# A one-core graph layer: first loads reordered and laid out anew, the last block in three pieces with its flag made earlier

## The diff under test

1. `xT` is stored on the host so that each group of 512 columns is contiguous. Group 0 is loaded by ScalarE's queue, group 1 ahead of all chunks by SyncE's queue, group 2 behind two chunks, and from tile 2 on one group more stands ahead of each tile. The epilogue's weights are loaded after tile 1's filtering, and the identity only in the slow path.
2. The last block is in pieces of 512, 256 and 256 rows, the last of which has a PSUM bank of its own, so all its matmuls into the second half have 256 columns instead of 512. In the last tile each projection is issued behind three quarters of the next piece's matmuls. The bias of the last piece is put into PSUM by a matmul of a row of ones.
3. Pieces 0 and 1 are scaled by ScalarE (which also stores them); the last piece is finished by VectorE, which takes over all of the Newton step but the power, and is stored by SyncE's queue.
4. The count and the flag are made ahead of the pieces, and VectorE, GpSimd and SyncE read the flag ahead of their last work.

```diff
-PIECES = ((0, 4), (4, 4))
+PIECES = ((0, 4), (4, 2), (6, 2))
 ...
+        last_acc = psum("last_acc", [P, BANK], F32)
...
+        LAST = len(PIECES) - 1
+        NPIECES = len(PIECES)
+        def piece_accumulator(n):
+            k0, ks = PIECES[n]
+            return last_acc[:, 0:ks * P] if n == LAST else accT[:, 1, k0 // TC, (k0 % TC) * P:(k0 % TC + ks) * P]
...
         @block.sync
         def _(sp):
             def load_xT(q):
-                sp.dma_start(hid[:, q, :], xT[:, q * TC * P:(q + 1) * TC * P]).then_inc(xT_loaded[q], 16)
-
-            def load_chunks(t):
-                for c in range(TC):
-                    sp.dma_start(ring[:, t, c, :], adj_tiles[0, t, :, c, :]).then_inc(
-                        chunk_loaded[t * TC + c], 16)
+                sp.dma_start(hid[:, q, :], xT_tiles[q]).then_inc(xT_loaded[q], 16)
+            def load_chunk(t, c):
+                sp.dma_start(ring[:, t, c, :], adj_tiles[0, t, :, c, :]).then_inc(chunk_loaded[t * TC + c], 16)
...
             sp.dma_start(wp_sb[:, :], w_proj).then_inc(wp_loaded, 16)
-            load_xT(0)
-            load_chunks(0)
             load_xT(1)
+            load_chunk(0, 0)
+            load_chunk(0, 1)
             load_xT(2)
-            load_chunks(1)
+            load_chunk(0, 2)
+            load_chunk(0, 3)
+            load_xT(3)
+            for c in range(TC):
+                load_chunk(1, c)
             for t in range(2, NT):
-                for q in (2 * t - 1, 2 * t):
+                for q in (2 * t, 2 * t + 1):
                     if q < NT:
                         load_xT(q)
...
             load_x(x_rows[NIB - 1], GROUPS)
-
             sp.wait_ge(flag_ready, 1)
-            with sp.If(sp.value_load(select_flag[0:1, 0:1], min_val=0, max_val=1) > 0):
+            chosen = sp.value_load(select_flag[0:1, 0:1], min_val=0, max_val=1)
+            k0, ks = PIECES[LAST]
+            sp.wait_ge(piece_normed, 1)
+            sp.dma_start(out_rows[NIB - 1, :, k0:k0 + ks, :], norm_sb[:, k0:k0 + ks, :]).then_inc(last_stored, 16)
+            with sp.If(chosen > 0):
+                sp.wait_ge(piece_product, NPIECES)
+                sp.wait_ge(paired, NIB * NT)
+                sp.wait_ge(piece_added, NPIECES)
...
+            sp.wait_ge(last_stored, 16)
...
+            pool.wait_ge(flag_ready, 1)
+            chosen = pool.value_load(select_flag[0:1, 0:1], min_val=0, max_val=1)
+            for n, (k0, ks) in enumerate(PIECES[:LAST]):
                 g = slice(k0, k0 + ks)
                 pool.wait_ge(piece_aggregated, n + 1)
+                nc.gpsimd.tensor_tensor(neg_mean[:, g], moments[:, g, 0], pool_const[:, 3, g], ALU.mult)
                 inverse_deviation(pool, moments[:, g, 1], EPILOGUES + n, g, piece_rstd_ready)
-
-            pool.wait_ge(flag_ready, 1)
-            with pool.If(pool.value_load(select_flag[0:1, 0:1], min_val=0, max_val=1) > 0):
+                pool.wait_ge(piece_rstd_ready, n + 1)
+                nc.gpsimd.tensor_tensor(shift[:, g], neg_mean[:, g], rstd[:, g], ALU.mult).then_inc(
+                    piece_shift_ready, 1)
+            k0, ks = PIECES[LAST]
+            g = slice(k0, k0 + ks)
+            pool.wait_ge(last_step, 1)
+            nc.gpsimd.tensor_tensor(rstd0[:, g], var_eps[:, g], pool_const[:, 1, g], ALU.pow).then_inc(last_power, 1)
+            with pool.If(chosen > 0):
+                pool.wait_ge(piece_normed, 1)
+                pool.wait_ge(piece_stored, 16 * LAST)
...
+                        else:
+                            for dst, src in ((wg_sb[:, :], w_gcn), (bias_g[:, :], b_gcn.partition_broadcast(P))):
+                                act.dma_start(dst, src).then_inc(epilogue_weights_loaded, 16)
...
+            act.dma_start(hid[:, 0, :], xT_tiles[0]).then_inc(xT_loaded[0], 16)
             act.dma_start(bias_p[:, :], b_proj.partition_broadcast(P)).then_inc(bias_p_loaded, 16)
-            for dst, src in ((wg_sb[:, :], w_gcn), (bias_g[:, :], b_gcn.partition_broadcast(P)),
-                             (ident[:, :], identity)):
-                act.dma_start(dst, src).then_inc(epilogue_weights_loaded, 16)
...
                 act.wait_ge(piece_product, n + 1)
-                i0, i1 = k0 * P, (k0 + ks) * P
-                nc.scalar.copy(aggT[:, i0:i1], accT[:, 1, :, :].rearrange("p a i -> p (a i)")[:, i0:i1]).then_inc(
-                    piece_copied, 1)
-            for n, (k0, ks) in enumerate(PIECES):
-                act.wait_ge(piece_normed, n + 1)
+                nc.scalar.copy(aggT[:, k0 * P:(k0 + ks) * P], piece_accumulator(n)).then_inc(piece_copied, 1)
+            act.wait_ge(stored, 16 * EPILOGUES)
+            for n, (k0, ks) in enumerate(PIECES[:LAST]):
+                act.wait_ge(piece_shift_ready, n + 1)
+                for k in range(k0, k0 + ks):
+                    last = nc.scalar.activation(norm_sb[:, k, :], y_sb[:, k, :], ACT.Identity,
+                                                bias=shift[:, k:k + 1], scale=rstd[:, k:k + 1])
+                last.then_inc(piece_scaled, 1)
+                act.wait_ge(piece_scaled, n + 1)
                 act.dma_start(out_rows[last_b, :, k0:k0 + ks, :], norm_sb[:, k0:k0 + ks, :]).then_inc(
                     piece_stored, 16)
-            act.wait_ge(stored, 16 * EPILOGUES)
-            act.wait_ge(piece_stored, 16 * len(PIECES))
             act.wait_ge(flag_ready, 1)
             with act.If(act.value_load(select_flag[0:1, 0:1], min_val=0, max_val=1) > 0):
+                act.dma_start(ident[:, :], identity).then_inc(ident_loaded, 16)
+                act.wait_ge(piece_stored, 16 * LAST)
+                act.wait_ge(last_stored, 16)
...
+            act.wait_ge(piece_stored, 16 * LAST)
...
+            dve.wait_ge(counted, NIB)
+            nc.vector.reduce_max(bound[:, 0:1], counts[:, 0:ROWT], AX_X).then_inc(flag_step, 1)
+            dve.wait_ge(flag_step, 1)
+            nc.vector.tensor_scalar(above[:, :], bound[:, 0:1], TOPK / 2, None, ALU.is_gt).then_inc(flag_step, 1)
+            dve.wait_ge(rows_above, 1)
+            nc.vector.tensor_scalar(select_flag[:, :], counts[:, ROWT:ROWT + 1], 0.5, None,
+                                    ALU.is_gt).then_inc(flag_ready, 1)
+            dve.wait_ge(flag_ready, 1)
+            chosen = dve.value_load(select_flag[0:1, 0:1], min_val=0, max_val=1)
             dve.wait_ge(x_loaded, 16 * NIB)
             dve.wait_ge(normed, EPILOGUES)
             for n, (k0, ks) in enumerate(PIECES):
                 ys, xs = y_sb[:, k0:k0 + ks, :], x_sb[:, k0:k0 + ks, :]
+                projection = turned[:, n % 2, 0:ks * D].rearrange("p (k d) -> p k d", d=D)
                 dve.wait_ge(piece_projected, n + 1)
-                nc.vector.tensor_tensor(
-                    ys, turned[:, n, 0:ks * D].rearrange("p (k d) -> p k d", d=D),
-                    bias_g[:, :].unsqueeze(1).broadcast_to([P, ks, D]), ALU.add).then_inc(piece_biased, 1)
-                dve.wait_ge(piece_biased, n + 1)
-                nc.vector.scalar_tensor_tensor(out=ys, in0=ys, scalar=0.0, in1=xs, op0=ALU.max,
+                if n < LAST:
+                    nc.vector.tensor_tensor(ys, projection, bias_g[:, :].unsqueeze(1).broadcast_to([P, ks, D]),
+                                            ALU.add).then_inc(piece_biased, 1)
+                    dve.wait_ge(piece_biased, n + 1)
+                    projection = ys
+                nc.vector.scalar_tensor_tensor(out=ys, in0=projection, scalar=0.0, in1=xs, op0=ALU.max,
                                                op1=ALU.add).then_inc(piece_added, 1)
                 dve.wait_ge(piece_added, n + 1)
                 for k in range(k0, k0 + ks):
                 for k in range(k0, k0 + ks):
                     last = nc.vector.bn_aggr(moments[:, k, :], bn[:, k, :])
                 last.then_inc(piece_aggregated, 1)
+            k0, ks = PIECES[LAST]
+            g = slice(k0, k0 + ks)
+            dve.wait_ge(piece_aggregated, NPIECES)
+            nc.vector.tensor_scalar(var_eps[:, g], moments[:, g, 1], EPS, None, ALU.add).then_inc(last_step, 1)
+            nc.vector.tensor_scalar(half_var[:, g], moments[:, g, 1], EPS, -0.5, ALU.add,
+                                    ALU.mult).then_inc(last_step, 1)
+            dve.wait_ge(last_power, 1)
+            dve.wait_ge(last_step, 2)
+            nc.vector.tensor_tensor(newton[:, 0, g], rstd0[:, g], rstd0[:, g], ALU.mult).then_inc(last_step, 1)
+            dve.wait_ge(last_step, 3)
+            nc.vector.tensor_tensor(newton[:, 1, g], newton[:, 0, g], half_var[:, g], ALU.mult).then_inc(last_step, 1)
+            dve.wait_ge(last_step, 4)
+            nc.vector.scalar_tensor_tensor(out=rstd[:, g], in0=newton[:, 1, g], scalar=1.5, in1=rstd0[:, g],
+                                           op0=ALU.add, op1=ALU.mult).then_inc(last_step, 1)
             dve.wait_ge(stored, 16 * EPILOGUES)
-            for n, (k0, ks) in enumerate(PIECES):
```

(118 more changed lines are left out.)

## What the kernel has to compute

```python
sim = jnp.tanh(adj * adj)
filt = sim * (adj > 0)
vals, idx = jax.lax.top_k(filt, 350)          # keep the 350 largest of a row
new_adj = zeros_like(filt).at[rows, idx].set(where(keep, vals, 0.0))
h2 = jnp.tanh(x @ W_proj + b_proj)
feat = jax.nn.relu(new_adj @ (h2 @ W_gcn) + b_gcn)
out = _layernorm(x + feat)
```

## Where the time went without the edit

| | before |
|---|---|
| median of 3 runs | 940.85 us |
| the profiled execution's own time | 941.03 us |
| its span | 939.2 us |
| TensorE matmul busy | 914.3 us (97%), 2369 instructions |
| VectorE busy | 842.6 us (90%) |
| ScalarE busy | 811.3 us (86%) |
| GpSimd busy | 186.8 us (20%) |
| HBM traffic | 300 GB/s over the span |
| share of TensorE in the chain that ended last | 97% |

### One profiled run, no edit

The page is one execution under the profiler, slowest core; times in us unless marked ns, Lnnn a source line. Parts: engine busy times, 40 slices in busy tenths (PEclk is TensorE's granted clock), DMA queues, the critical chain, the costliest instruction groups (busy, mean ns, idle before and its releaser), DMA issues.

```text
span 939.2 us, 6127 instructions
## 1 busy us (share of the span) xinstructions
PE 914.3 (97%) x2369; PEld 422.6 (45%) x2369; DVE 842.6 (90%) x443; ACT 811.3 (86%) x311; POOL 186.8 (20%) x86
## 2 busy tenths in 40 slices
PE   5999999999999999999999999999999999999994
PEld 3554444444444444444444444444444444444442
DVE  4799999999999999989998999989999899998943
ACT  4899979989898998979899798988989799897940
POOL 0000000082002900046000740009100190004601
PEclk9999999999999999999999999999999999999997
DMA  8999988879887898878988799887988789887300
GB/s 331 418 424 429 363 315 306 313 274 336 329 289 288 315 330 322 297 275 326 336 306 314 269 325 344 288 318 285 328 323 301 273 313 343 310 317 269 112 22 24
DMA packets 39008, 281.77 MB, mean 300 GB/s; under 512 B 2753, under 2 KB 19777, under 8 KB 22849
## 3 DMA queue, kind: packets, MB, share of 16 engines
q1 hardware_dynamic: 30064, 276.90, 79.3%
q10 hardware_dynamic: 8912, 4.46, 1.6%
HBM read 277.15 MB, written 4.19 MB: 300 GB/s over the span
## 4 chain that ended last, share of the span: by engine, by line
PE 97%; DMA 1%; POOL 0%; DVE 0%; SPq 0%; issue 0%; DVEq 0%
PE accT L628 93%; PE turned L657 1%; DMA hid<-xT 1%; PE accT L610 1%; PE turned L610 1%; PE accT L640 1%; SPq L238 0%; POOL rstd L210 0%; PE counts L650 0%; DVE norm_sb L533 0%; PE turned L666 0%; DVE bn L523 0%; DVE y_sb L515 0%; DVE y_sb L519 0%; POOL var_eps L208 0%
## 5 line engine op out<-in xcount | busy, mean ns | idle before, releaser
L628 PE MATMUL accT<-ring,hid 128*128 128x512 f32 x2032 | 877.5, 593 | 0.0
L628 PEld LDWEIGHTS accT<-ring,hid 128*128 128x128 f32 x2032 | 384.9, 190 | 476.3 <-issue 475.8
L327 ACT ACTIVATE ring<-ring 128x4096 f32<-128x4096 f32 x126 | 452.1, 3615 | 3.4 <-DVE ring L410 0.7
L324 ACT ACTIVATE ring<-ring 128x4096 f32<-128x4096 f32 x88 | 317.8, 3611 | 79.2 <-DVE ring L422 76.0
L439 DVE SCALAR_TENSOR_TENSOR pair_mark<-ring 128x4096 bf16<-128x4096 f32 x56 | 247.6, 4421 | 39.1 <-issue 29.1
L422 DVE TENSOR_SCALAR ring<-ring 128x4096 f32<-128x4096 f32 x88 | 198.6, 2284 | 7.4 <-DMA ring<-adj_tiles 7.4
L410 DVE SCALAR_TENSOR_TENSOR ring<-ring 128x4096 f32<-128x4096 f32 (+1 forms) x46 | 176.8, 3863 | 0.1
L224 POOL TENSOR_TENSOR neg_mean<-moments,pool_const 128x8 f32<-128x8 f32 x7 | 15.1, 2154 | 699.3 <-DVE moments L477 699.3
L444 DVE TENSOR_TENSOR marks<-marks,pair_mark 128x4096 bf16<-128x4096 bf16 x56 | 128.3, 2292 | 1.9
L210 POOL TENSOR_TENSOR rstd<-var_eps,pool_const 128x8 f32<-128x8 f32 (+1 forms) x9 | 41.9, 4660 | 0.7
L439 DVE SCALAR_TENSOR_TENSOR marks<-ring 128x4096 bf16<-128x4096 f32 x8 | 35.3, 4417 | 0.0
(11 more groups left out here) (38 smaller groups left out, 163.9 us busy)
## 6 DMA issues: line engine op xcount, KB each, us to landing
ring<-adj_tiles SPq DMA_DIRECT2D x126, 2048.0 KB, 7.8
hid<-xT SPq DMA_DIRECT2D x16, 256.0 KB, 19.0
ring<-adj_tiles SPq DMA_DIRECT2D x8, 512.0 KB, 9.2
x_sb<-x SPq DMA_DIRECT2D x8, 512.0 KB, 9.0
out<-norm_sb ACTq DMA_DIRECT2D x7, 512.0 KB, 8.9
out<-norm_sb ACTq DMA_DIRECT2D x2, 256.0 KB, 2.3
wp_sb<-w_proj SPq DMA_DIRECT2D x1, 64.0 KB, 2.9
bias_p<-b_proj ACTq DMA_DIRECT2D x1, 64.0 KB, 4.1
```

The lines of the kernel that those rows point to most:

```text
L324: nc.scalar.activation(ring[:, t % R, :, :], ring[:, t % R, :, :], ACT.Square).then_inc(act_squared, 1)
L327: nc.scalar.activation(ring[:, t % R, :, :], ring[:, t % R, :, :], ACT.Tanh).then_inc(filtered, 1)
L628: last = nc.tensor.matmul(accT[:, parity, a, :], hid[:, t, c * D:(c + 1) * D], ring[:, t % R, c, a * BANK:(a + 1) * BANK], start=(t == 0 a ...
```

## A guess before measuring

The prediction took TensorE to bound the kernel, so that only head and tail could move: 940.85 - 0.5 (head) - 0.2 (pieces) - 1.5 (flag, store) + 0.2 (matmuls) = 938.85 us; predicted 938.8 us, 936.8 to 941.0 in 8 of 10 cases.

## Timing with the edit

The edit hardly moved the run time (-0.22%).

| | before | after |
|---|---|---|
| median of 7 runs each | 940.85 us | 939.17 us |
| lowest to highest | 940.59 to 941.26 | 937.50 to 939.42 |
| span of the profiled execution | 939.2 us | 937.3 us |
| TensorE busy, its records | 914.3 us, 2369 | 916.8 us, 2499 |

The medians differ by 1.7 us (0.18%). The ratio is taken of the means: 0.9978, 95% interval 0.9969 to 0.9987, which is 2.1 us. So the change is faster, clear of the noise. The seven runs fall into two groups: five lie at 939.12 to 939.42 us with a mean granted clock of 0.992 to 0.994, two at 937.50 and 937.77 us with 0.996.

The account below looks back on a forecast made before the run.

Parts of the forecast that it names:

- The head: At the kernel's start: new load order removes TensorE's idle time and tile 2 starts earlier, about 0.5 us saved.
- the strongest way to the other side: Before tile 2: TensorE idles 3 us or more, its clock falls; with visible weight loads 4 us; slower 0.12.
- The pieces: In the tail: first piece's statistics start earlier, GpSimd still has three in a row; last scaling 0.2 us earlier.
- The flag and the smaller store: At the program's end: reading the flag ahead and storing half as much takes about 1.5 us off.
- Matmuls of 256 columns: In the last block: shorter matmuls add 128 instruction records, counted as 0.2 us lost.

## Looking back

### Why the prediction was right in its sum and wrong in two of its terms

The kernel became faster because the flag, on which all engines branch, is made and read ahead of the last block's pieces and no longer behind them: this alone took the kernel before from 941.23 to 938.13 us. The reordered first loads gave 1.4 to 1.8 us of it back.

The prediction was 938.8 us by four terms; 939.17 us was measured, inside its range of 936.8 to 941.0 us. Two terms were far off, by some 2 us and by 1.6 us, and nearly cancelled: that the sum came out so close is luck. The gain is 0.18% by the medians and 0.22% by the means, and so lies right at the 0.2% at which the prediction parted "faster" (0.52) from "the same" (0.36).

**The head: predicted 0.5 us saved, measured 1.4 to 1.8 us lost.** The prediction was that the new order takes away an idle time of TensorE at the start and that tile 2 (the third tile of the matrix) then starts 0.5 us earlier. Right was that the idle time for the second group of xT would shrink (5.18 us before, 2.48 us after), that tiles 0 and 1 would end earlier, and that tile 2 would bound it, since its data land at 25.02 us before and after. The step that failed came next: the prediction took the start of tile 2 as what counts, and put the work behind it into the sum at its old length. TensorE now runs ahead, idles 4.28 us, and does the first four records of tile 2 at 0.86 us each instead of 0.43 us. So 0.36 us are won at its start and 1.7 us lost in it. The prediction named this as the strongest way to the other side, with a chance of 0.12 for slower, and priced it, with visible weight loads, at 4 us; it happened in the profiled run, at less than half of that price. The runs showed 1.4 us (the new head put alone into the kernel before: 942.28 against 940.90 us) and 1.8 us (the old head put back: 937.39 against 939.17 us). With the idle time filled by four matmuls whose result nobody reads the changed kernel took 937.82 us. Even where the clock seems to have held, the new head won nothing: the changed kernel's two fastest runs took 937.50 and 937.77 us, with the old head it took 937.39 us. The Trainium skill, TensorE: Matmul & The Clock Gate, What's actually happening, has the clock at 1.2 or 2.4 GHz by how busy the array has recently been; the trace agrees, with a granted clock of 0.50 over 35 to 38 us, behind the idle time, and 1.00 over 38 to 44 us, behind the first four records; with the idle time filled it is 1.00 over 35 to 44 us.

**The pieces: predicted 0.2 us saved, 0.4 us measured.** In place of two pieces of 512 rows there are three of 512, 256 and 256. The last scaling ended 16.83 us behind the start of the last tile's work with the old head and new tail (932.87 less 916.04), and 17.20 us before the change (933.21 less 916.01): 0.4 us. It is small for the reason that the prediction gave: three pieces pass GpSimd one behind the other, and the last power of 0.70 us waits for the piece ahead. The times agree: 3.5 us faster than before with the whole new tail (937.39 against 940.90 us), 3.1 us with the flag alone (938.13 against 941.23 us, on another chip).

**The flag and the smaller store: predicted 1.5 us saved, measured 3.1 us for the flag alone. This is the main cause of the gain.** The prediction took ScalarE's reading behind the landed store, and the size of that store, for what binds. The runs showed otherwise: with only ScalarE's waits moved the kernel took 940.81 us against 941.23 us, within the noise, and with the flag made and read ahead, and nothing else, 938.13 us. Before the change the flag was made behind the last scaling, at 934.0 us, and the program ended 5.2 us later, while the last store's packets were through at 935.3 us. After it, the end follows the store: its packets are through at 936.3 us and the span ends at 937.3 us. Of the 6.0 us from the last scaling to the end, 0.8 us was the making of the flag itself. Late reading has a part in the gain, but only once the flag is early: where ScalarE and SyncE read an early flag behind the landed stores, it costs 1.2 us (938.59 against 937.39 us). The smaller store has none that shows: the end lies 2.8 us behind the last scaling with a last store of 256 KB (flag alone) and with one of 128 KB (the whole change). The Trainium skill, Advanced Engine Details and Errata, Control Flow Timing, gives about 108 ns for a compare-and-branch; by that figure, as an estimate, the comparing and branching is only a small part of the 5.2 us. No run here timed it. So it is shown that the late flag costs this time, but not through which step: how the 5.2 us divide between the reading, the branch over the slow path and the loads of instructions at 936.2 us stays open.

**Matmuls of 256 columns: predicted 0.2 us lost, 0.3 us measured.** From the start of tile 2 to the end of the last block's fifteenth tile it is 881.2 us with them (34.86 to 916.04) and 880.9 us without (35.12 to 916.01): 0.3 us for 120 more records, from one profile of each. The prediction's way to the other side also had weight loads that show under the shorter matmuls. They did not: these records follow each other at 0.215 us, half of the 0.43 us of 512 columns.

So the net gain of 1.7 us is 3.5 us from the tail, most of it by the flag, less 1.8 us by the head.

### What to carry to other kernels

A decision that all engines read and branch on belongs as early as its data allow, ahead of the last work and not behind it: what comes behind it is paid by the whole program, also where the branch isn't taken. Loading the first operands earlier is worth nothing where the next tile's data bound the start, and can cost time when TensorE then idles and restarts at the lower clock; look at where the idle time goes, not only at whether it went. And measure the parts of such a change one by one: here one part gave back half of what another won.

### What the runs showed of the hardware

- An idle time of 4.28 us brought TensorE to the lower level in the profiled run, and one of 0.86 us, in the run that read the flag late, did not: its tile 2 took 7.11 us. One of 1.04 us, in the run with ScalarE's waits moved, did not either. The same kernel seems to fall on either side: seven runs of the change lie in two groups some 1.5 us apart, the faster with the higher mean clock (0.996 against 0.992 to 0.994), but only a run of the slower group left a trace.
- The row of the granted clock can miss a slow stretch at the start of a program. In the kernel before, tile 0 takes 8.31 us instead of 7.03 us, and its weight loads at 17.39, 18.25 and 19.10 us stand 0.85 to 0.86 us apart, as at the lower level, while the granted clock reads 1.00 from 16.5 to 24.7 us. So the distance between records has to be read too.
- fp32 records of 256 columns follow each other at 0.215 us, half of the 0.43 us of 512 columns, though the weight load's record of 0.19 us, which overlaps them, is nearly as long.
- GpSimd's power takes 1.01 us for 4 columns in the kernel before (1.12 us in the changed one) and 0.70 us for 2, so a smaller piece saves less than its share.
